# First edge pass of a two-layer graph network: vector products by component, and the weighting of old tiles at another place in the loop body

## The edit

Each tile's product of 96 rows by 480 columns becomes three products of 32 rows by 160 columns, one per component. The column blocks of the three are laid out so that a component's blocks are identical in kind (scalar part in two halves, y0 part, plus and minus part of the cross product). Two tiles go together: in turn 0, 1 and 2 the first tile takes component 0, 1, 2 and the second takes 1, 2, 0, into the two banks, and a turn waits until the turn before it has ended (`turn_made`). The turns stand between other products of the body. The combination of a tile has five parts (96, 64, 64, 128 and 128 columns) in place of four (96 and three times 128), read from PSUM in strided blocks. The one-hots of the next group (`hot_places`), and in bodies that start no batch also its `weigh`, move from the start of a body to the end of the body in front, ahead of the instruction that makes `gv`.

```diff
@@ -65,11 +65,17 @@
 HEADS = ((V0, CV // H), (V1, CV // H), (SC, CS // H), (V2, CV // H))
 HW = D + 2 * CV
-RUNS = ((V2, 3 * CV), (V1, 2 * CV + CS), (SC, 2 * CV + CS), (V0, 2 * CV + CS))
-U_AT = (0, 96, 224, 352)
-UW = 480
-SUMS = [(2 * p + t, c) for p in range(T // 2) for c in range(4) for t in range(2)]
+U_OF = (1, 0, 2)
+UC = 160
+U_S, U_Y, U_PLUS, U_MINUS = ((1, 3), (0, 1), (3, 4)), 2, (4, 4, 1), (0, 3, 0)
+PS_BANK = 512
+RUNS = ((0, V2, 3), (1, SC, 2), (1, V1, 2), (2, SC, 4), (3, V0, 4))
+SUMS = [(2 * p + t, c) for p in range(T // 2) for c in range(len(RUNS)) for t in range(2)]
 SUM_NO = {s: n for n, s in enumerate(SUMS)}
 U_BANK = (3, 4, 3, 4)
...
@@ -482,14 +489,13 @@
                         ld(wLr[r + h * CS // H:r + (h + 1) * CS // H, h:h + 1], a)
                 Wh, Wl = w["Wv_vlin"], w["Ws_vlin"]
-                for k, to in ((2, 0), (0, 1), (1, 2)):
-                    ld(wUg[32 * k:32 * k + 32, to * CV:(to + 1) * CV], Wh[64:96, :])
-                for j, (s_at, plus, minus) in enumerate(((32, 0, 96), (0, 64, 96), (64, 0, 32))):
-                    a, b, at = (j + 1) % 3, (j + 2) % 3, U_AT[1 + j]
-                    ld(wUg[32 * j:32 * j + 32, at + s_at:at + s_at + CS], Wl[64:96, :])
-                    ld(wUg[32 * b:32 * b + 32, at + plus:at + plus + CV], Wh[96:128, :])
-                    ld(wUg[32 * a:32 * a + 32, at + minus:at + minus + CV], Wh[96:128, :])
+                for j in range(3):
+                    block = lambda n: wUg[32 * j:32 * j + 32, CV * n:CV * n + CV]
+                    for half in range(2):
+                        ld(block(U_S[j][half]), Wl[64:96, CV * half:CV * half + CV])
+                    ld(block(U_Y), Wh[64:96, :])
+                    ld(block(U_PLUS[j]), Wh[96:128, :])
+                    ld(block(U_MINUS[j]), Wh[96:128, :])
                     for k, name in enumerate(("w2_vs", "w2_vv0", "w2_vv1")):
                         ld(w2col[32 * j:32 * j + 32, k:k + 1], w[name].rearrange("(a o) -> a o", o=1))
                 ld(wUs[64:128, 0:CS], Wl[0:64, :])
...
@@ -1125,20 +1131,35 @@
                                             g_dst[b].rearrange("p (t c) -> p t c", t=T),
                                             ALU.add).then_inc(feat_added.sem, 1)
+                def terms_of(t, c):
+                    at = lambda n: PS_BANK * U_BANK[t] + CV * n
+                    by_block = lambda v: v.rearrange("p (k w) -> p k w", w=CV)
+                    if c == 0:
+                        return by_block(all_ps[:, at(0):at(15)])[:, 12:1:-5, :]
+                    if c == 1:
+                        return by_block(all_ps[:, at(6):at(9)])[:, 0:3:2, :]
+                    if c == 2:
+                        return by_block(all_ps[:, at(0):at(15)])[:, 11:2:-8, :]
+                    first = at(0) if c == 3 else at(4)
+                    return all_ps[:, first:first + 2 * 9 * CV].rearrange("p (j w) -> p j w", j=2)[:, :, 0:2 * CV]
                 def combine(g, t, c):
                     if c == 0:
                         wait(dve, u_made, g, t)
                         wait(dve, t0_made, g, 4 * t + 3)
                     else:
                         wait(dve, comb, g, SUM_NO[t, c - 1])
-                    if c == 1:
+                    if c == 2:
                         wait(dve, zeroed, g)
-                    at, n = RUNS[c]
-                    h = ht[g.off % 8]
-                    nc.vector.scalar_tensor_tensor(
-                        h[:, t, at:at + n], ps[:, U_BANK[t], U_AT[c]:U_AT[c] + n],
-                        e_pay[g.off % 4][:, t, Y_AT + c:Y_AT + c + 1], h[:, t, at:at + n],
-                        ALU.mult, ALU.add).then_inc(comb.sem, 1)
+                    y, at, n = RUNS[c]
+                    h = ht[g.off % 8][:, t]
+                    if c == 2:
+                        h = h[:, at:at + 6 * CV].rearrange("p (k w) -> p k w", k=2)[:, :, 0:CV]
+                    else:
+                        h = h[:, at:at + n * CV].rearrange("p (k w) -> p k w", k=n if n < 4 else 2)
+                    nc.vector.scalar_tensor_tensor(h, terms_of(t, c), e_pay[g.off % 4][:, t, Y_AT + y:Y_AT + y + 1], h,
+                                                   ALU.mult, ALU.add).then_inc(comb.sem, 1)
                 def product(j, k):
                     wait(dve, l_made, j, (1, 1, 3, 3, 4)[k])
...
@@ -1149,6 +1170,14 @@
                     nc.vector.tensor_tensor(by_tile(prod[k]),
                                             ps[:, at:at + 2, 256 * half:256 * half + 256].rearrange("p b (i e) -> p b i e", i=2),
                                             by_tile(fT[f]), ALU.mult).then_inc(prod_made.sem, 1)
+                def hot_places(k):
+                    wait(dve, place_made, batch_in(k))
+                    wait(dve, sm_made, k.back(2))
+                    u = k.off % 8
+                    nc.vector.tensor_tensor(local[k.b], places[:, :].unsqueeze(1).broadcast_to([Q, T, Q]),
+                                            place[:, T * u:T * u + T].unsqueeze(2).broadcast_to([Q, T, Q]),
+                                            ALU.is_equal).then_inc(local_made.sem, 1)
                 def weigh(k):
                     b, u = k.b, k.off % 8
...
@@ -1161,10 +1190,6 @@
                             ht[u][:, :, a:a + H * n].rearrange("p t (h a) -> p t h a", h=H),
                             e.unsqueeze(3).broadcast_to([Q, T, H, n]), ALU.mult).then_inc(vx_made.sem, 1)
                     nc.vector.tensor_copy(vx[b][:, :, D:SW], e).then_inc(vx_made.sem, 1)
-                    wait(dve, place_made, batch_in(k))
-                    nc.vector.tensor_tensor(local[b], places[:, :].unsqueeze(1).broadcast_to([Q, T, Q]),
-                                            place[:, T * u:T * u + T].unsqueeze(2).broadcast_to([Q, T, Q]),
-                                            ALU.is_equal).then_inc(local_made.sem, 1)
                 def scan_tiles(s):
                     wait(dve, spread_kept, s)
...
@@ -1243,7 +1268,8 @@
                     g, n, k, s = j.back(1), j.ahead(1), j.back(LAG), batch_of(j)
                     if batch_of(g):
                         next_rows(batch_of(g))
-                    if k.exists():
+                    later = k.ahead(1)
+                    if batch_of(g) and k.exists():
                         weigh(k)
                     if s:
                         scan_tiles(s)
...
@@ -1257,14 +1283,14 @@
                         product(j, 0)
                         product(j, 1)
                     if old:
-                        for t, c in SUMS[0:8]:
+                        for t, c in SUMS[0:len(SUMS) // 2]:
                             combine(g, t, c)
                     if new:
                         product(j, 2)
                         product(j, 3)
                         product(j, 4)
                     if old:
-                        for t, c in SUMS[8:16]:
+                        for t, c in SUMS[len(SUMS) // 2:]:
                             combine(g, t, c)
                         wait(dve, comb, g)
                         v = ht[g.off % 8][:, :, V0:V0 + 2 * CV]
...
@@ -1275,6 +1301,10 @@
                     if n.exists():
                         features(n)
                         radial(n)
+                    if later.exists():
+                        hot_places(later)
+                        if not s:
+                            weigh(later)
                     if new:
                         wait(dve, tg_made, j)
                         wait(dve, v_made, j)
...
@@ -1431,13 +1461,23 @@
                         ins = mm(ps[:, 2, t * 96:(t + 1) * 96], sg[:, t * Q:(t + 1) * Q], wUs, start=True, stop=True)
                     ins.then_inc(us_made.sem, 1)
-                def vectors_terms(g, t):
-                    if t == 0:
+                def vectors_terms(g, pair, turn):
+                    if turn == 0 and pair == 0:
                         wait(pe, gv_made, g)
                         wait(pe, comb, g.back(1))
-                    if t >= 2:
-                        wait(pe, comb, g, SUM_NO[t - 2, 3])
-                    mm(ps[:, U_BANK[t], 0:UW], gv[:, t * Q:(t + 1) * Q], wUg[0:96, :], start=True, stop=True).then_inc(u_made.sem, 1)
+                    elif turn == 0:
+                        wait(pe, comb, g, len(SUMS) // 2 - 1)
+                    else:
+                        wait(pe, turn_made, g, 2 * pair + turn - 1)
+                    for t, k in ((2 * pair, turn), (2 * pair + 1, (turn + 1) % 3)):
+                        ins = mm(ps[:, U_BANK[t], UC * U_OF[k]:UC * U_OF[k] + UC], gv[32 * k:32 * k + 32, t * Q:(t + 1) * Q],
+                                 wUg[32 * k:32 * k + 32, :], start=True, stop=True)
+                        if turn == 2:
+                            ins.then_inc(u_made.sem, 1)
+                    if turn < 2:
+                        ins.then_inc(turn_made.sem, 1)
                 def sum_rows(k, t, s):
                     if not k.exists():
```

(27 more changed lines are left out.)

## What the kernel has to compute

```python
out_s = concatenate([w_ss * s * y0, w_vv0 * einsum('eci,ei->ec', v, y1) / SQRT3])
out_v = concatenate([(w_sv * s)[:, :, None] * y1[:, None, :],
                     w_vs * v * y0,
                     w_vv1 * cross(v, y1) / SQRT2], axis=1)
...
m2_s, m2_v = _cg_tp(val_s, val_v, y0, y1, w2_ss, w2_sv, w2_vs, w2_vv0, w2_vv1)
hs = (m2_s @ Ws_vlin).reshape(e, H, AS_)
hv = einsum('ecx,cd->edx', m2_v, Wv_vlin).reshape(e, H, AV, 3)
h = concatenate([hs, hv.reshape(e, H, AV * 3)], axis=-1)
agg = segment_sum(alpha * h, dst, num_segments=n)
```

## Where the time went without the edit

| what | before |
|---|---|
| time, median of 3 runs (lowest to highest) | 4224.38 us (4220.46 to 4227.4) |
| the profiled execution's own time | 4231.87 us |
| its span | 4230.3 us |
| granted TensorE clock, mean over the span | 0.909 |
| TensorE busy, 1200 to 1400 us from the start | 182.43 us of 200 |
| VectorE busy in the same stretch | 130.41 us of 200 |
| ScalarE busy in the same stretch | 111.11 us of 200 |

### Its profile

The page is one execution under the profiler, slowest core; times in us unless marked ns, Lnnn a source line. Parts: engine busy times, 40 slices in busy tenths (PEclk is TensorE's granted clock), DMA queues, the critical chain, the costliest instruction groups (busy, mean ns, idle before and its releaser), DMA issues. The chain is left out here.

```text
span 4230.3 us, 81730 instructions
## 1 busy us (share of the span) xinstructions
PE 3476.1 (82%) x17800; PEld 2206.3 (52%) x17800; DVE 2929.7 (69%) x7684; ACT 2107.2 (50%) x7981; POOL 2382.5 (56%) x1939
## 2 busy tenths in 40 slices
PE   4788875999999989889989998367888888488888
PEld 3566653455555555555555554235555555355555
DVE  7666653666666666666666665247888888599998
ACT  4444443555555555555555554135666666433333
POOL 3777765444344344344444440356888888676766
PEclk9999999998899889889989987568999999799999
DMA  2222222122222222222222221139999999500000
GB/s 57 52 56 57 57 64 46 42 63 57 52 61 59 51 60 59 52 59 61 52 57 59 55 57 31 37 83 205 199 197 205 194 198 205 100 22 16 23 4 8
DMA packets 415820, 324.90 MB, mean 77 GB/s; under 512 B 189299, under 2 KB 340109, under 8 KB 415410
## 3 DMA queue, kind: packets, MB, share of 16 engines
q1 hardware_dynamic: 294015, 204.82, 17.4%
q0 software_dynamic: 121520, 117.34, 16.0%
HBM read 215.66 MB, written 106.25 MB: 76 GB/s over the span
## 5 line engine op out<-in xcount | busy, mean ns | idle before, releaser
L1095 POOL DMA_INDIRECT room<-src_rows,room x416 | 397.4, 955 | 903.2 <-DMA room<-in_order 638.5
L1306 ACT ACTIVATE room<-ps 128x164 f32<-128x164 f32 (+7 forms) x1105 | 429.6, 409 | 760.3 <-PE ps L1512 371.0
L1932 POOL DMA_INDIRECT aggs<-room x416 | 652.1, 1567 | 161.2 <-issue 78.4
L1149 DVE TENSOR_TENSOR room<-ps,room 128x512 f32<-128x512 f32 x520 | 328.9, 682 | 331.4 <-PE ps L1423 331.4
L597 POOL DMA_INDIRECT in_order<-room x416 | 410.0, 986 | 223.4 <-issue 125.5
L1095 POOL DMA_INDIRECT room<-dst_rows,room x416 | 452.0, 1086 | 140.3 <-issue 140.3
L1138 DVE SCALAR_TENSOR_TENSOR room<-ps,room 128x128 f32<-128x128 f32 (+1 forms) x1664 | 445.9, 334 | 97.8 <-PE ps L1440 63.1
L1440 PE MATMUL ps<-room 96*128 96x480 f32 x832 | 391.8, 594 | 1.4 <-DVE room L1138 1.4
L1354 ACT ACTIVATE room<-ps,room 128x32 f32<-128x32 f32 (+1 forms) x1664 | 328.9, 314 | 86.3 <-PE ps L1431 86.3
L1455 PE MATMUL ps<-room 128*128 128x164 f32 x832 | 246.0, 382 | 131.0 <-DVE room L1165 103.5
L2340 ACT ACTIVATE room<-ps 128x500 f32<-128x500 f32 (+1 forms) x350 | 169.7, 499 | 344.1 <-PE ps L2402 282.4
(11 more groups left out here) (326 smaller groups left out, 7490.6 us busy)
## 6 DMA issues: line engine op xcount, KB each, us to landing
room<-proj_rows SPq DMA_DIRECT2D x416, 272.0 KB
sums<-room SPq DMA_DIRECT2D x416, 82.0 KB
room<-in_order SPq DMA_DIRECT2D x208, 52.0 KB, 2.0
aggs<-room SPq DMA_DIRECT2D x108, 78.1 KB
room<-aggs SPq DMA_DIRECT2D x20, 390.6 KB
proj_rows<-room SPq DMA_DIRECT2D x27, 265.6 KB
in_order<-room POOLq DMA_INDIRECT x416, 2.2
room<-src_rows,room POOLq DMA_INDIRECT x416
```

What stands on the lines that cost most here:

```text
L1095: nc.gpsimd.indirect_dma_start(to[b][:, t * D:(t + 1) * D], None, table, bass.IndirectOffsetOnAxis(ap=e_pay[q][:, t, c:c + 1].bitcast(I32) ...
L1149: nc.vector.tensor_tensor(by_tile(prod[k]), ps[:, at:at + 2, 256 * half:256 * half + 256].rearrange("p b (i e) -> p b i e", i=2), by_tile( ...
L1306: nc.scalar.activation(out_, in_, ACT.Copy, scale=scale).then_inc(ev.sem, 1)
L1932: nc.gpsimd.indirect_dma_start(aggs[t], bass.IndirectOffsetOnAxis(ap=m_first[k.off % 4][:, t:t + 1], axis=0), m_msg[b][:, t, :], None, com ...
```

## Timing with the edit

Slower: a run takes 8.5% more time than it did.

The changed kernel takes 4588.19 us (median of 4, 4581.18 to 4594.51) against 4225.89 us for the kernel before in the same comparison: a ratio of 1.0854, 95% interval 1.0828 to 1.088, and 362 us more. The time is far outside the predicted range, on the other side.

A forecast was written before the change was run, and what follows sets the result against it. No engine was taken as full: TensorE and VectorE hand work to and fro. Per body -0.65 + 0.3 + 0.2 - 0.25 = -0.4 us, times 104, about 42 us off 4224.38, gave 4182 us, range 4125 to 4232 us.

The forecast's parts named there:

- The turns and row sums in the middle of the body delay the next large product by about 0.2 us: Mid-body on TensorE: turns and row sums placed there were to hold up the next large product, +0.2 us per body.
- Turn 0 stands before the products that VectorE waits for: 0.3 us more: On TensorE: the first turn, about 0.3 us long, was to delay the products VectorE needs, +0.3 us per body.
- The move: Weighting an old group and building its one-hots before the gated vectors, in VectorE's idle time, was to save 0.65 us per body.
- The combinations: VectorE's 0.55 us waits for products mostly go; two more parts per half cost 0.15 us each; net -0.25 us, first half.
- The strongest way to a slower kernel: 32-row pairs do not overlap, turns cost 0.55 us: about 0.35 us per body lost, 4260 us; chance of slower 0.15.

## Review

### Why the prediction was wrong

The main cause is the place of the first turn of the second pair of tiles. (A turn is one component's product for each of two tiles; a weight product is a pair of products of 64 rows by 256 columns whose results VectorE multiplies; a row sum is the summing of one tile's weighted rows; a plain body is a loop body that handles no batch.) That turn waits for VectorE to finish combining the first pair, and it stands ahead of work that needed no such wait. TensorE idles there for 1.16 us, a chain of short products runs after the wait instead of in it, and the granted clock falls to its lower level right behind the wait in 65 of 72 plain bodies. With a weight product and a row sum put ahead of the turns, and nothing else changed, the kernel took 4250.98 us instead of 4588.19. Even so the split does not pay: with the products as before and the moved work alone the kernel took 4138.86 us.

**The clock was left out.** The prediction worked with durations at the full clock and had no term for the clock. It is the larger loss in a plain body: one of the changed kernel takes 20.48 us at a mean granted clock of 0.83, and 17.42 us at 1.00. With TensorE kept busy through the wait by products nobody reads, 70 of 72 plain bodies held 1.00, at 17.51 us, and the time was 4390.35 us. The warning was in the profile of before: a mean granted clock of 0.909, and one or two of the six plain bodies between batches that lost the clock, as one of 19.50 us at 0.82 instead of 16.47 at 1.00. Neither the wait nor the 32-row turns do it in nearly every body alone; the kernel before, with a wait of 1.08 us at another place, lost the clock in 19 of 72 plain bodies. With the wait kept at 1.02 us but 96 rows in every turn 70 of 72 plain bodies held the clock (4398.64 us), and with 32-row turns and a wait of 0.27 us 71 held it (4250.98 us). What in the 96-row turns kept the clock up stays open: they differ from the 32-row turns in rows and in length, 0.74 us instead of 0.47. The Trainium skill (TensorE: Matmul & The Clock Gate, A second HAM failure mode: psum-queue depth-cycling) tells of a kernel whose TensorE "micro-idles between MM groups frequently enough that HAM oscillates"; HAM is its name for what grants the clock. By that, the trace agrees: the clock goes between its two levels in nearly every body, behind an idle of 1.16 us. The bodies that handle a batch lost too, 122 of the 350 us by which the pass grew, at clocks of 0.61 and 0.63 in the two looked at where 0.83 and 0.73 stood before; how they lost it was not examined.

**"The turns and row sums in the middle of the body delay the next large product by about 0.2 us" was the step that failed on the path.** From the end of the combinations of the first pair of tiles to the next large product (128 rows by 512 columns) lie 3.04 us (1057.53 to 1060.57) where there were 1.85 (1521.12 to 1522.97). The prediction gave its 0.2 us no working. Before, VectorE's three multiplications ended right ahead of that product (1522.92). Now TensorE's chain behind the wait sets the stretch: turn 0.47, weight product 0.63, turn 0.47, row sum 0.48, turn 0.54, row sum 0.39, in sum 2.98 us. That term was +1.2 us and not +0.2. With the weight product and the row sum put ahead of the turns the stretch took 2.13 us.

**"Turn 0 stands before the products that VectorE waits for: 0.3 us more" was 0.67.** From the first row sum to VectorE's first multiplication the time went from 2.61 to 3.28 us. A turn takes 0.47 us and not 0.3: the products of different rows overlap only in part (with 96 rows in each product a turn takes 0.74 us). And the turn stands between two weight products that used to run together: together they took 1.06 us from start to next start, apart 0.63 each, so 0.20 us is lost. 0.47 + 0.20 is the 0.67. The Trainium skill (TensorEngine Tiling (Array Packing), Key Properties) says that a change of the tiling mode drains TensorE. By that, the two weight products could no longer overlap; no run here separates it from the plain order.

**The move was right, and worth more than was said.** It was priced at 0.65 us per body. TensorE's row sum started 1.84 us after the gated vectors instead of 2.44, and with the move alone a plain body took 15.87 instead of 16.47 us at the full clock and the kernel 4138.86 us. The forecast had no clock here either: only 1 of 72 plain bodies lost it then, against 19 before.

**The combinations were right in the net, by luck.** From VectorE's first multiplication to the end of the first half the time went from 4.05 to 3.85 us, 0.2 less against 0.25 forecast. Both parts were overpriced: the waits within the stretch fell by 0.35 us (0.57 to 0.22) and not by 0.55, and the two more parts for a pair cost 0.15 us together (2.34 instead of 2.19), not 0.15 each.

Measured per plain body at the full clock: -0.60 + 0.67 + 0.99 - 0.11 = 0.95 us, the 0.99 being 1.2 less 0.2 for the combinations, rounded; the last term is the stretch from the large product to the gated vectors (5.41 instead of 5.52). The forecast was -0.4. The strongest way to a slower kernel that the prediction named, 32-row pairs that do not overlap, would have given 4260 us by its sum; the products did overlap in part, and that was not what made it slow.

### What to carry to other kernels

A product that must wait for another engine belongs behind all the work that need not wait, in the order of its own engine: here that order was worth 337 us. When work is taken from TensorE, look whether its granted clock is already below one in the profile of before, and where it falls; here a wait of 1.16 us among thin products cost 3.06 us per plain body through the clock. Price small products from their spacing in the trace, switches between shapes included, not from the columns of a long one.

### What was not expected of the hardware

Adding useless work made the kernel faster: three products of 128 rows by 224 columns in the wait, which raised TensorE's busy time in a plain body from 15.57 to 16.82 us, took 198 us off 4588.19 us; the granted clock stayed at 1.00 in 70 of 72 plain bodies.

The fall settled into a fixed rhythm: body after body took 20.48 us, with the clock lost behind the same wait and regained in the large products each time, while the kernel before lost it in one or two of six plain bodies.

Splitting four products of 96 rows by 480 columns into twelve of 32 rows by 160 did not halve their time on TensorE: six turns of about 0.5 us are 3 us per body, against 3.2 us before (eight records, at about 0.4 us from start to start).
